# Second expert weights loaded early over dead attention buffers, and products nobody reads before the second expert stage

**Profiler page.** How to read it: one execution, slowest core, us unless ns; L and a number is a source line. 1 busy time by engine, 2 the same in 40 slices (tenths; PEclk the granted TensorE clock), 3 DMA queues, 4 the chain that set the end, 5 groups by cost and what they waited for, 6 DMA issues and landing times. The chain is left out here.

```text
span 1050.1 us, 17011 instructions
## 1 busy us (share of the span) xinstructions
PE 842.2 (80%) x4784; PEld 683.3 (65%) x4784; DVE 651.2 (62%) x1845; ACT 398.7 (38%) x1078; POOL 376.2 (36%) x416
## 2 busy tenths in 40 slices
PE   0775777724889988999934999993399999999995
PEld 0544434413535556999933888882399999999995
DVE  5884888896658785876645788876333343343331
ACT  2432112104853324666613555431143434434331
POOL 7673000000112226766324453303443443444421
PEclk9996555556999988999975999996599999999998
DMA  7004122411262002565734665216511111111100
GB/s 232 15 22 103 38 55 53 61 26 35 92 272 118 1 1 78 180 185 167 150 107 134 224 221 201 61 41 246 176 30 34 42 37 37 42 36 38 40 18 21
DMA packets 61726, 96.38 MB, mean 92 GB/s; under 512 B 18671, under 2 KB 50096, under 8 KB 60426
## 3 DMA queue, kind: packets, MB, share of 16 engines
q1 hardware_dynamic: 37543, 61.60, 17.8%
q0 software_dynamic: 10688, 29.27, 10.1%
q10 hardware_dynamic: 13408, 4.47, 1.9%
HBM read 63.81 MB, written 28.66 MB: 88 GB/s over the span
## 5 line engine op out<-in xcount | busy, mean ns | idle before, releaser
L1982 PEld LDWEIGHTS f_bank<-f_xT,ctx_sb 128*128 128x128 f32 x1248 | 147.6, 194 | 4.0 <-issue 2.2
L1982 PE MATMUL f_bank<-f_xT,ctx_sb 128*128 128x128 f32 x1248 | 148.0, 278 | 1.6 <-ACT f_xT L1918 1.6
L1997 PE MATMUL f_bank<-f_w,ctx_sb 128*128 x624 | 141.0, 380 | 0.0
L1997 PEld LDWEIGHTS f_bank<-f_w,ctx_sb 128*128 128x128 f32 x624 | 115.8, 190 | 14.0
L2082 DVE TENSOR_TENSOR xres<-f_bank,f_b 128x256 f32<-128x256 f32 x39 | 16.6, 425 | 168.6 <-PE f_bank L1997 168.6
L1918 ACT ACTIVATE f_xT<-f_bank,f_lgb 128x128 f32<-128x128 f32 x78 | 31.5, 453 | 175.4 <-PE f_bank L1970 175.4
L1382 POOL DMA_INDIRECT rows<-ys,slot x64 | 65.3, 1020 | 88.0 <-DVE xres L1562 44.4
L1872 POOL DMA_INDIRECT out<-xres,f_row_out x39 | 39.2, 1004 | 156.2 <-DVE xres L2085 156.2
L1081 PEld LDWEIGHTS e_bank<-e_buf,e_xT 128*128 128x128 f32 x640 | 76.4, 196 | 1.0
L1081 PE MATMUL e_bank<-e_buf,e_xT 128*128 128x128 f32 x640 | 76.4, 279 | 0.0
L851 POOL DMA_INDIRECT rows<-xn,e_gidx x56 | 55.0, 983 | 26.1 <-issue 14.0
(11 more groups left out here) (358 smaller groups left out, 1797.0 us busy)
## 6 DMA issues: line engine op xcount, KB each, us to landing
ys<-e_arena SPq DMA_DIRECT2D x20, 512.0 KB, 3.6
l_w<-in_l_w SPq DMA_DIRECT2D x8, 1024.0 KB, 10.2
f_w<-in_l_w SPq DMA_DIRECT2D x4, 2048.0 KB, 15.9
xres<-in_x SPq DMA_DIRECT2D x4, 1024.0 KB, 9.5
e_w<-in_w SPq DMA_DIRECT2D x1, 4096.0 KB, 13.7
xr<-xres SPq DMA_DIRECT2D x8, 512.0 KB, 3.4
xn<-rows SPq DMA_DIRECT2D x6, 512.0 KB, 2.9
e_w<-in_w SPq DMA_DIRECT2D x1, 2048.0 KB, 17.5
```

Source lines behind the costliest of these rows:

```text
L1982: ins = pe.matmul(bank[4 * u + f // 4][:, (f % 4) * P:(f % 4 + 1) * P], w1_now[:, kb, f * P:(f + 1) * P], xT[u][:, kb, :], start=(kb == 0) ...
L1997: ins = pe.matmul(bank[4 * u + RES][:, 0:D], hT[u][:, f, :], flat2(flat2b(w2[:, f:f + 1, bass.ds(e, 1), :])), start=(f == 0), stop=(f == F ...
```

**Timings so far.**

| what | value |
|---|---|
| time, median of 3 runs | 1056.19 us (1055.11 to 2193.43) |
| the profiled execution: its time, and its span | 1051.95 us, 1050.1 us |
| TensorE, VectorE, ScalarE, GpSimd busy, share of the span | 80%, 62%, 38%, 36% |
| mean granted TensorE clock | 0.869 |

**Task.**

```python
x = x + _L0_xattn_ref(ctx_1024, _layernorm(x))          # time warping
x = x + _L0_ffn_ref(_layernorm(x), ...)                 # 16 experts, top 2
x = x + _L1_xattn_ref(_layernorm(x), ctx_1024, ...)     # cross attention, 77 context rows
x = x + _L1_ffn_ref(_layernorm(x), ...)                 # 8 experts, top 1

def _L1_ffn_ref(input_features, centroids, ln_g, ln_b, w1, b1, w2, b2):
    x = input_features.reshape(-1, Df)
    aff = x @ centroids.T
    assign = jnp.argmax(aff, axis=1)
    order = jnp.argsort(assign)
    xs, es = x[order], assign[order]
    alpha = sigmoid(aff of the expert picked)
    for e in range(nE):
        h = _layernorm(xs, ln_g[e], ln_b[e])
        h = jax.nn.relu(h @ w1[e].T + b1[e])
        ye = xs + h @ w2[e].T + b2[e]
        y = y + jnp.where((es == e)[:, None], ye, 0.0)
    out_sorted = alpha * y + (1.0 - alpha) * xs
    return out_sorted[jnp.argsort(order)].reshape(Bf, Sf, Df)
```

**Change tried.** The buffer of the second weights, `l1_w2`, is now made before the attention, and the attention's large buffers are carved out of it. Three of its eight blocks (3 MB) are loaded by the sync queue in the attention's last half, behind the last readers of what lies there; the other five (5 MB) are issued first in the expert stage. The second biases `b2` are issued only when the store of the factors has landed. In `assign_slots` an exclusive running sum takes the place of a memset, a copy and a subtraction, and `aside`, the reciprocal that GpSimd waits for, is put in the middle of it; the later reciprocals move ahead of tables too. TensorE gets products of the identity with 512 columns whose results nobody reads: four before the index products, one before each later chunk of them, eight behind them. `assign_slots` is used by the first expert stage too, without `aside`.

```diff
-def assign_slots(dve, chain, r, ohs, slots, ne, rank_ps, tot_ps, s_mask, s_rank):
+def assign_slots(dve, chain, r, ohs, slots, ne, rank_ps, tot_ps, s_mask, s_rank, aside=None):
...
+    chain(dve.memset(ex[:, 0:1], 0.0))
     dve.wait_ge(s_rank, 1)
     chain(dve.tensor_copy(totE.rearrange("p e t -> p t e"), tot_ps))
...
-    chain(dve.tensor_tensor_scan(cumf, flat, flat, 0.0, ALU.add, ALU.max))
-    chain(dve.memset(sst[:, 0:1], 0.0))
-    chain(dve.tensor_copy(sst[:, 1:ne + 1], cum[:, :, NT - 1]))
-    chain(dve.tensor_tensor(cnt, sst[:, 1:ne + 1], sst[:, 0:ne], ALU.subtract))
...
+    chain(dve.tensor_tensor_scan(ex[:, 1:n + 1], flat, flat, 0.0, ALU.add, ALU.max))
...
+    chain(dve.tensor_tensor(cnt, end, first, ALU.subtract))
...
     chain(dve.tensor_tensor_scan(tend, tl, tl, 0.0, ALU.add, ALU.max))
+    if aside:
+        aside()
     chain(dve.tensor_tensor(delta, tend, tl, ALU.subtract))
...
-    chain(dve.tensor_tensor(cumf, cumf, flat, ALU.subtract))
...
@@ the cross attention
-        qmod = sb(ctx, "a_qmod", [P, B, KD, C])
...
+        mem, used = k["l1_w2"][:, :, :, :].rearrange("p f e d -> p (f e d)"), [0]
...
+        qmod = carve(B * KD * C).rearrange("p (b k c) -> p b k c", b=B, k=KD)
...
             for p in range(E1 // 2, NP):
+                if p == NP - 2:
+                    sp.wait_ge(q["sim"], B)
+                    sp.wait_ge(q["adr"], B)
+                    sp.wait_ge(q["out"], 9)
+                    sp.dma_start(k["l1_w2"][:, 0:W2_FIRST, :, :], a["l1_w2"][:, 0:W2_FIRST, :, :]).then_inc(k["s_w2"], 16)
                 rows_out(p)
...
@@ the second expert stage, sync engine
+            for f in range(W2_FIRST, FB):
+                sp.dma_start(w2[:, f:f + 1, :, :], a["l1_w2"][:, f:f + 1, :, :]).then_inc(s_w2, 16)
             for dst, name in ((b1[:, :, :], "b1"), (lgb[:, :, :], "lgb")):
                 sp.dma_start(dst, a[name]).then_inc(w_in, 16)
+            sp.wait_ge(q["side_out"], 16)
             sp.dma_start(b2[:, :, :].rearrange("p e n -> p (e n)"), a["L1_ffn_b2"].rearrange("e n -> (e n)").partition_broadcast(P)).then_inc(w_in, 16)
-            for c in range(4):
-                sp.dma_start(w2[:, 2 * c:2 * c + 2, :, :], a["l1_w2"][:, 2 * c:2 * c + 2, :, :]).then_inc(s_w2, 16)
...
@@ TensorE
+            def keep_busy(n):
+
+                for _ in range(n):
+                    pe.matmul(bank[0][:, :], ident, cst[:, 0:512], start=True, stop=True)
+
             pe.wait_ge(q["hot_p"], 1)
+            keep_busy(4)
             for t in range(NT):
                 if t % CHUNK == 0:
+                    if t:
+                        keep_busy(1)
                     pe.wait_ge(q["hot_l"], t // CHUNK + 1)
...
             ins.then_inc(q["used"], 1)
+            keep_busy(8)
...
@@ VectorE
+            def first_spread():
+                dve.wait_ge(q["part"], REFINED)
+                dve.reciprocal(rstd[:, :], tt).then_inc(q["recip"], 1)
+
             assign_slots(dve, chain, r, (oh,), [slot[:, :]], NE,
...
-                         q["slot"], q["rank"])
-            dve.wait_ge(q["part"], REFINED)
-            dve.reciprocal(rstd[:, :], tt).then_inc(q["recip"], 1)
+                         q["slot"], q["rank"], first_spread)
+            dve.wait_ge(q["root2"], 1)
+            dve.reciprocal(tt, t0).then_inc(q["recip"], 1)
...
                               cst[:, C_IOTA:C_IOTA + NTL1].unsqueeze(1).to_broadcast([P, NT, NTL1]), ALU.is_equal).then_inc(q["hot_e"], 1)
+            dve.wait_ge(q["part"], REFINED2)
+            dve.reciprocal(t0, tt).then_inc(q["recip"], 1)
...
-            dve.wait_ge(q["root2"], 1)
-            dve.reciprocal(tt, t0).then_inc(q["recip"], 1)
             low_bits(0)
             low_bits(1)
-            dve.wait_ge(q["part"], REFINED2)
-            dve.reciprocal(t0, tt).then_inc(q["recip"], 1)
-            low_bits(2)
             dve.wait_ge(q["part"], ALL_PARTS)
             dve.reciprocal(side[:, :, 4], alpha).then_inc(q["side"], 1)
+            low_bits(2)
             low_bits(3)
```

More of the change, by code:

```diff
@@ L35 @@
 assert RPL * (LANES - 1) == C
+W2_FIRST = 3
 PLACE0 = 127 * P
@@ L98, in pick_first_max @@
     chain(dve.tensor_tensor(oh, rev.unsqueeze(1).to_broadcast([P, nt, ne]), wide(t1), ALU.is_equal))
-def assign_slots(dve, chain, r, ohs, slots, ne, rank_ps, tot_ps, s_mask, s_rank):
-    totE, cum, sst, cnt, ti, tl, tend, delta, red = (r[n] for n in (
-        "totE", "cum", "sst", "cnt", "ti", "tl", "tend", "delta", "red"))
-    t3 = r["t3"]
+def assign_slots(dve, chain, r, ohs, slots, ne, rank_ps, tot_ps, s_mask, s_rank, aside=None):
+    totE, ex, cnt, ti, tl, tend, delta, red, t3 = (r[n] for n in ("totE", "ex", "cnt", "ti", "tl", "tend", "delta", "red", "t3"))
     if len(ohs) == 2:
@@ L110, in assign_slots @@
     dve.engine_nop().then_inc(s_mask, 1)
+    chain(dve.memset(ex[:, 0:1], 0.0))
     dve.wait_ge(s_rank, 1)
     chain(dve.tensor_copy(totE.rearrange("p e t -> p t e"), tot_ps))
-    flat, cumf = totE.rearrange("p e t -> p (e t)"), cum.rearrange("p e t -> p (e t)")
-    chain(dve.tensor_tensor_scan(cumf, flat, flat, 0.0, ALU.add, ALU.max))
-    chain(dve.memset(sst[:, 0:1], 0.0))
-    chain(dve.tensor_copy(sst[:, 1:ne + 1], cum[:, :, NT - 1]))
-    chain(dve.tensor_tensor(cnt, sst[:, 1:ne + 1], sst[:, 0:ne], ALU.subtract))
+    flat, n = totE.rearrange("p e t -> p (e t)"), ne * NT
+    chain(dve.tensor_tensor_scan(ex[:, 1:n + 1], flat, flat, 0.0, ALU.add, ALU.max))
+    cum = ex[:, 0:n].rearrange("p (e t) -> p e t", e=ne)
+    first, end = cum[:, :, 0], ex[:, 1:n + 1].rearrange("p (e t) -> p e t", e=ne)[:, :, NT - 1]
+    chain(dve.tensor_tensor(cnt, end, first, ALU.subtract))
     chain(dve.tensor_scalar(ti, cnt, float(P - 1), None, ALU.add))
@@ L121, in assign_slots @@
     chain(dve.tensor_tensor_scan(tend, tl, tl, 0.0, ALU.add, ALU.max))
+    if aside:
+        aside()
     chain(dve.tensor_tensor(delta, tend, tl, ALU.subtract))
-    chain(dve.scalar_tensor_tensor(delta, delta, float(P), sst[:, 0:ne], ALU.mult, ALU.subtract))
-    chain(dve.tensor_tensor(cumf, cumf, flat, ALU.subtract))
+    chain(dve.scalar_tensor_tensor(delta, delta, float(P), first, ALU.mult, ALU.subtract))
     chain(dve.tensor_tensor(cum, cum, delta.unsqueeze(2).to_broadcast([P, ne, NT]), ALU.add))
     chain(dve.tensor_tensor(t3, rank_ps, cum.rearrange("p e t -> p t e"), ALU.add))
+    by_t = flat.rearrange("p (t e) -> p t e", e=ne)
     for oh, slot in zip(ohs, slots):
-        chain(dve.tensor_tensor(totE.rearrange("p e t -> p (e t)").rearrange("p (t e) -> p t e", e=ne), oh, t3, ALU.mult))
-        chain(dve.tensor_reduce(red, totE.rearrange("p e t -> p (e t)").rearrange("p (t e) -> p t e", e=ne), AX.X, ALU.add))
+        chain(dve.tensor_tensor(by_t, oh, t3, ALU.mult))
+        chain(dve.tensor_reduce(red, by_t, AX.X, ALU.add))
         chain(dve.tensor_copy(slot, red))
@@ L265, in build @@
         l1_w1 = sb(late, "l1_w1", [P, KD, E1, F1])
-        s_w1 = sem("s_w1")
+        l1_w2 = sb(late, "l1_w2", [P, FB, E1, D])
+        s_w1, s_w2 = sem("s_w1"), sem("s_w2")
         gscore = sb(late, "l1_gscore", [P, NT, 2 * E1])
@@ L747, in phase_moe0 @@
         r = {"totE": mask.rearrange("p t e -> p (t e)").rearrange("p (e t) -> p e t", e=NE), "t3": t3, "mask": mask,
-             "cum": scb.rearrange("p t e -> p (t e)").rearrange("p (e t) -> p e t", e=NE), "sst": sb(ctx, "e_sst", [P, NE + 1])[:, :],
+             "ex": ebuf[:, 0:NE * NT + 1],
              "ti": sb(ctx, "e_ti", [P, NE], I32)[:, :], "red": small[:, 2, 0:NT],
@@ L1291, in phase_xattn, with carve @@
         ctx_sb = k["ctx_all"]
-        wqv = sb(ctx, "a_wqv", [P, 3, KD, XW])
-        qmod = sb(ctx, "a_qmod", [P, B, KD, C])
-        brow = sb(ctx, "a_brow", [P, B, C])
-        cval = sb(ctx, "a_cval", [P, B, XW])
+        mem, used = k["l1_w2"][:, :, :, :].rearrange("p f e d -> p (f e d)"), [0]
+        def carve(n):
+            used[0] += n
+            return mem[:, used[0] - n:used[0]]
+        qmod = carve(B * KD * C).rearrange("p (b k c) -> p b k c", b=B, k=KD)
+        brow = carve(B * C).rearrange("p (b c) -> p b c", b=B)
+        cval = carve(B * XW).rearrange("p (b n) -> p b n", b=B)
+        wqv = carve(3 * KD * XW).rearrange("p (j k n) -> p j k n", j=3, k=KD)
         st4 = sb(ctx, "a_st4", [P, TPP, 6])
@@ L1309, in four @@
             return [[sb(ctx, f"a_{name}{g}{u}", shape) for u in range(2)] for g in range(2)]
-        sim, nmx, ssum, att = two("sim", [P, TPB, C]), two("nmx", [P, TPB]), two("ssum", [P, 2 * TPB]), two("att", [P, TPB, C])
+        sim = [carve(TPB * C).rearrange("p (i c) -> p i c", i=TPB) for u in range(2)]
+        nmx, ssum, att = two("nmx", [P, TPB]), two("ssum", [P, 2 * TPB]), two("att", [P, TPB, C])
         gmn, erow, esum, battn = two("gmn", [1, 1]), two("erow", [1, S]), two("esum", [1, 2]), two("battn", [P, TPB])
-        xn, hcT, prT, wp, attT = (four(n, s) for n, s in (("xn", [P, TPB, D]), ("hcT", [P, KD, S]), ("prT", [P, KD, S]),
```

(21 more changed lines are left out.)

**After the run.** New time over old: 0.9934, so faster.

The changed kernel takes 1049.22 us, median of 7 runs, against 1055.11 us for the kernel before beside it; the ratio, taken from the fast executions alone (one of each kernel, 1362.41 and 2193.43 us, is left out), is 0.9934 with a 95% interval of 0.9906 to 0.9962. The profiled execution took 1045.64 us with a span of 1043.7 us, against 1051.95 and 1050.1 us before.

What follows compares the result with a forecast made beforehand. At the second expert stage's start a VectorE and GpSimd chain through the factor store, first fetch and first products sets the time; 4 + 3 - 0.5 + 2.1 - 1 = 7.6 us off 1056.2 gives 1048.5 us, range 1043.5 to 1054.0.

Steps and rivals of the forecast that it cites:

- The store of the factors, from 8.4 us to an estimated 4.5 us: Second expert stage's start: the 128 KB store takes 4.5 us instead of 8.41 beside the weights, about 4 us less.
- the remaining 5 MB are through before the store is issued: Second expert stage's start: 5 MB of second weights take some 12 us at 425 GB/s, through near 732.
- The store issued about 3 us earlier: Second expert stage's start: reciprocal moves from 727.05 to behind the scan at 723.77, bringing the store about 3 us earlier.
- The shorter store and its earlier issue, 4 us and 3 us, as separate terms: Second expert stage's start: 4 us from the shorter store and 3 us from its earlier issue, added in the sum.
- The row numbers, 0.5 us lost: Before the first fetch: row numbers, ready at 741.37 before, come at about 741, taking perhaps 0.5 us of the 7.
- The clock, 2.1 us gained: Second expert stage's first 32 products: TensorE kept busy before them, 3.87 us instead of 5.97, 2.1 us less.
- The second biases behind the store, 1 us lost: Second expert stage: 1 MB of biases starts behind the store; ScalarE waits, then turns the first tile in, about 1 us lost.
- The way to the other side: Second expert stage: dense products delay index products several us, late biases hold VectorE and ScalarE, fetch no earlier: about 1058 us.

**Why the prediction was right, and where its terms were not.**

The prediction was 1048.5 us, range 1043.5 to 1054.0, within 2%: a gain of 7.6 us on 1056.2 us (which makes 1048.6). The kernel takes 1049.22 us against 1055.11 us for the kernel before beside it, ratio 0.9934: a gain of 5.9 us. Times below that are "after the stage's start" count from the second expert stage's first VectorE operation; the factors are the five numbers per row that are stored before the first tile's rows can be fetched; the dense products are the ones whose results nobody reads. The main cause of the gain is that the 8 MB of second weights no longer fill the queues while the 128 KB of factors are stored: the store lands 20.1 us after the stage's start instead of 28.3 us. With the loads alone put back the store landed at 28.2 us and the first tile's 32 products ended at 40.6 us, as late as before the change (40.3), where the whole change has 34.6; the ratio to the kernel before was 0.9994.

Up to the end of the first 32 products, the early load without the new order and the dense products (with the second biases still behind the store) gained 2.8 us, the new order of VectorE's steps alone nothing, both together 8.3 us, and the dense products took 2.6 us of that back: 5.7 us. The direction and the main cause were forecast rightly. That the number came so near was in part luck: the time to beat was 1.1 us lower beside the changed kernel, and terms that were wrong made up for each other. In the prediction's own terms the measured sum is: the store landed 8.2 us earlier (7 forecast), the row numbers took 3.1 of that (0.5 forecast), the dense products held TensorE 1.8 us longer (not in the sum), the upper clock gave 0.3 us in the transposes and 2.1 us in the products (2.1 forecast), and the biases cost nothing (1 forecast). That is 8.2 - 3.1 - 1.8 + 0.3 + 2.1 = 5.7 us, the measured gain.

- **The store of the factors, from 8.4 us to an estimated 4.5 us.** Right: it took 4.5 us after the change. That the remaining 5 MB are through before the store is issued was right too: the queues moved 420 GB/s from 720 to 731 us, and 105 GB/s from 731 to 737 us.
- **The store issued about 3 us earlier.** Too small: 4.27 us (19.87 to 15.60 us after the stage's start). The reciprocal that starts the chain came 3.2 us earlier, as read; from it to the store it took 10.9 us instead of 11.9, since four of GpSimd's steps that had taken 1.2 to 1.6 us beside VectorE's tables now ran ahead of the tables at 0.26 to 0.33 us, while others were stretched in their stead.
- **The shorter store and its earlier issue, 4 us and 3 us, as separate terms.** Wrong: they do not stand side by side. With the order of VectorE's steps alone the store was issued 4.25 us earlier, took 12.6 us and landed at 28.2 us: no gain at all (first tile's products done at 40.7 us). With the early load alone it landed at 23.7 us, and the products were done at 37.5 us. With both, and no dense products, they were done at 32.0 us. So the earlier issue is worth 5.5 us once the load is out of the way (3.65 us as the earlier store, the rest as a quicker fetch and quicker first products) and nothing before. What the prediction missed is that the store ends some 4 us after the load does, whenever it was issued: with the order alone the queues moved 427 GB/s from 744 to 746 us of that trace and 33 GB/s from 748 us to the landing at 751.5. The Trainium skill ("DMA: Bandwidth & Descriptors", section "Queues, rings and completion order") says that each transfer engine takes turns between queues packet by packet. The traces agree: the store is 4112 packets of some 32 bytes in its own queue, the load goes in packets of some 16 KB, and from 744 to 746 us of that trace 51 of the one kind and 52 of the other were moved. When the load was over, at 748 us, 3592 of the store's packets were still to go.
- **The row numbers, 0.5 us lost.** The first fetch needs this list as well as the factors, and this is the term that failed most. The list was written 0.75 us later after the stage's start than before (23.20 against 22.45), while the store had landed at 20.1, so the fetch waited 3.1 us for it. The cause is the dense products ahead of the index products, which make the list: the first four, begun at the low clock, took 6.39 us, and three more 0.95 us each. Without them the list was written at 19.32 us.
- **The clock, 2.1 us gained.** The first products did take 3.87 us instead of 5.97. But the eight dense products behind the index products held the first transposes until 1.9 us after the rows were ready. Against the same kernel without dense products the dense ones cost 2.6 us at this place (34.59 against 31.98 us): they made the transposes start 4.2 us later and gave back 0.3 us in the transposes and 1.3 us in the first products, which took 5.18 us without them, not 5.97. On the kernel before, the same products gained nothing (40.68 us): TensorE was idle for 4.4 us behind them, and the clock was down again. In the traces the 2.6 us last to the kernel's end (325.4 and 325.5 us from the stage's start with them, 322.8 us without), but their net effect on the median of the whole time is not settled: the ratios with and without them, 0.9929 to 0.9934 and 0.9944, lie within each other's intervals.
- **The second biases behind the store, 1 us lost.** Nothing was lost in the changed kernel: ScalarE, which waits for them, went on at 743.6 us, 4 us before TensorE had finished its dense products. The cost is there where these are not: with the early load alone the biases took 5.1 us, and the first fetch beside them was late: its transposes started 5.2 us after its issue, against 3.8 us before, so by the trace the loss of some 1.4 us came through the shared queues and hardly through ScalarE's wait; no run moved the biases alone.
- **The way to the other side** (the kernel slower, at about 1058 us, because the dense products hold up the index products by several us and the fetch comes no earlier) was real in its first half: the index products lost 3.9 us. The fetch was still 5.1 us earlier, because the store had been by far the later of the two (28.3 us after the stage's start against 22.5 for the list).

**What to carry to other kernels.**

When a small store or load stands on the path, look at what else is in the queues while it runs: here 128 KB cost 4.5 us alone and up to 12.6 us beside a bulk load, and issuing it earlier gained nothing until the bulk load was moved into a stretch where the queues were idle. Work put on an engine only to raise its clock has to end when the next real work is ready, and not long before: here, behind 4.4 us without work, the upper clock was gone with the first transposes. Such work runs in order, its first part at the low clock, and becomes the path when what it waited beside gets shorter. Terms that wait for the same event cannot be added; ask which of them still ends last when the others are taken away.

**What the runs showed of the hardware.**

A store of 4112 packets in its own queue landed 28.2 to 28.3 us after the stage's start in all four kernels whose 9 MB of loads began with the stage, though it was issued at 15.6 us in two and at 19.9 us in the others. While the load lasted, its queue and the store's moved as many packets as each other (52 and 51 in 2 us), some 16 KB of the one for some 32 bytes of the other. TensorE's clock stayed at the upper level through 4.4 us without work after a dense stretch and fell to 0.61 and 0.56 in the next two stretches, with the first transposes. At the attention's start, with the same count of TensorE's products in the first 20 us (48), the clock rose 20.5 to 20.9 us after the first transposes in three traces and 29.3 to 29.7 us after them in five, and the attention took 4.2 us longer there (163.6 to 163.8 against 159.4 to 159.5 us).
